# Thirteen more warming matmuls in the cross-attention stage of an attention and FFN kernel

## The chip, the cores and the metric

The kernel runs on the eight cores of one Trainium2 chip. Each core takes one of the eight batch elements and does the whole computation for it; the cores exchange nothing. The metric is the device time of the slowest core in microseconds, as the median of several executions.

## What is computed

Per core the input is 256 tokens of 256 features and a context of the same shape. The first stage is cross attention with 16 heads of 16 features; the second is a small two-layer transformer with local attention. Cut to the part around the change:

```
x = x + xattn(layernorm(x), ctx, ctx)          # 16 heads of 16 features
x = x + ffn(layernorm(x))                      # 2 layers: local attention, gated FFN

def xattn(q, k, v):
    qh, kh, vh = heads(q @ wq + bq), heads(k @ wk + bk), heads(v @ wv + bv)
    probs = softmax(einsum('bhqd,bhkd->bhqk', qh, kh) / 4, axis=-1)
    return merge(einsum('bhqk,bhkd->bhqd', probs, vh))
```

## The kernel before

The order of the work is written out by hand: for each engine a list of stages (the table `CROSS` for the cross attention, `LAYER` for each of the two layers) is walked once, and an engine does its stages strictly in that order, waiting on semaphores where a stage needs a result. The stages of the cross attention that matter here, with the lines at which they appear in the profile:

- The 16 heads stand in four groups of four. Each head has its features in a slot of 32 partitions, so the four heads of a group use the four row strips of the TensorE array, 32 rows each, side by side.
- `max_scores g` (L576) makes the raw scores of a group, four heads and two query halves, only to find each query's maximum. VectorE reduces each head's scores (`take`, L1018). ScalarE lays the maxima out (`spread`, L806), TensorE transposes them (`turn_max`, L584, full-height transposes), ScalarE copies the result out of the accumulator (`low_max`, L811), and VectorE forms the row of maxima (`row_max`, L1023). `turn_max` and its partners run three times: 0 for groups 0 and 1, 1 for group 2, 2 for group 3.
- `scores g, k` (L600 and L602) makes the scores of a group again, transposed, for key half k: for each of the four heads a product with the high part of the keys, one with the low part (L600), and one that subtracts the maxima (L602). All are 32 rows high.
- `cross_exp i` (L817) on ScalarE takes the exponential of head i's scores, both halves.
- `weigh_values g` (L614) multiplies a group's weights by the values: 16 matmuls of 128 rows and 32 columns. `copy_out` (L821) on ScalarE, `turn_out` (L622) on TensorE and `attend` on VectorE finish a group.
- After the last group the second layer norm follows, and its result y (`norm_y`, L990) starts the two layers (`turn_y`, L630).
- `warm` (L526) issues matmuls of a zero tile of 128 rows and 512 columns in bf16 into an accumulator bank that no stage of the cross attention uses. Nobody waits for them; they stand in TensorE's list wherever the table has them. The last number of an entry is how many; the others are only a label here.

TensorE's accumulators are eight banks. Seven of them go round in the order in which TensorE's list asks for them, and a stage that takes a bank waits for whoever reads the previous contents. Two such hand-overs matter: head 5's `scores` takes the bank that `cross_exp 3` frees, and heads 9 to 11 take those that `cross_exp` 4 to 6 free. `weigh_values 0` stands in TensorE's list directly behind `turn_max 2`, and that waits for ScalarE's `spread 2`, which stands in ScalarE's list behind `cross_exp 4`.

Of the kernel before, what the change touches and what calls it, by code (L numbers as in the profile page):

```python
# [115 lines left out]
def laid_out(given):  # L116
# [26 lines left out]
    for c in range(2):  # L143
# [15 lines left out]
CROSS = {  # L159
    "PE": [  # L160
        ("warm", 0, 17), ("keys", 0), ("keys", 1), ("turn_x",), ("keys", 2), ("queries", 0), ("queries", 1), ("max_scores", 0), ("keys", 3),
        ("queries", 2), ("max_scores", 1), ("queries", 3), ("xvalues",), ("max_scores", 2), ("warm", 3, 3), ("turn_max", 0), ("warm", 5, 2),
        ("scores", 0, 0), ("scores", 0, 1), ("max_scores", 3), ("turn_max", 1), ("scores", 1, 0), ("scores", 1, 1),
        ("turn_max", 2), ("weigh_values", 0), ("scores", 2, 0), ("scores", 2, 1), ("weigh_values", 1), ("turn_out", 0), ("scores", 3, 0), ("scores", 3, 1),
        ("turn_out", 1), ("weigh_values", 2), ("warm", 10, 2), ("turn_out", 2), ("weigh_values", 3), ("warm", 11, 2), ("turn_out", 3), ("warm", 12, 12)],
    "ACT": [
# [1011 lines left out]
```

## Time and profile before

| | us |
|---|---|
| median of 3 executions | 150.7 (150.53 to 151.09) |
| the profiled execution, its own time | 150.5 |
| span of its slowest core (core 1), first to last instruction | 148.7 |
| spans of all cores | 147.0 to 148.7 |
| TensorE busy in the span | 128.8 (87%) |
| ScalarE, VectorE, GpSimd busy | 85.8, 79.3, 64.0 |

The span counts from the first to the last instruction of a core; the execution's own time holds 1.8 us around it. Busy time of TensorE counts a matmul from its start to its modelled end, so it says nothing of how much of the array is at work. A clock column gives the share of TensorE's full speed that the chip granted: 1.00 is 2.4 GHz, 0.50 is 1.2 GHz.

### The profile page before, as it was taken

How to read it: one execution, taken by the hardware profiler on the slowest of the kernel's cores; microseconds unless marked ns; L12 is line 12 of the kernel's file. 1: busy time of each engine (PE TensorE's matmuls, PEld its weight loads, DVE VectorE, ACT ScalarE, POOL GpSimd, SP SyncE). 2: the span in 40 equal slices, each digit the busy share in tenths (PEclk: the TensorE clock that was granted, in tenths of full speed). 3: DMA queues.
4: the chain of work that ended last, by engine and by line, in shares of the span. 5: the costliest groups of instructions: out<-in, count | busy, mean ns of one | idle time of the engine just before them, and what ended most of it. 6: DMA issues, size and time to landing. Idle time of an engine off the chain costs nothing. (4 is left out here: it accounts for less than half of the span.)

```text
span 148.7 us, 2806 instructions; the slowest of 8 cores (147.0 to 148.7 us)
## 1 busy us (share of the span) xinstructions
PE 128.8 (87%) x932; PEld 94.1 (63%) x932; DVE 79.3 (53%) x259; ACT 85.8 (58%) x308; POOL 64.0 (43%) x62
## 2 busy tenths in 40 slices
PE   6758897789898999679988999999967898989992
PEld 2246573445443986457774899579835586769980
DVE  0524896720565199889317324217987961642502
ACT  4016366774911697699852767549958986243520
POOL 3213019993007899700002599976991000200600
PEclk9999999857999999999999999999999999999998
DMA  3868999970008547300000000020000000000002
GB/s 102 206 235 234 305 286 300 367 304 2 9 0 289 174 126 171 126 0 4 0 2 0 0 4 0 0 70 2 2 0 4 2 0 4 0 0 0 4 0 71
DMA packets 5992, 12.66 MB, mean 85 GB/s; under 512 B 606, under 2 KB 2138, under 8 KB 5978
## 3 DMA queue, kind: packets, MB, share of 16 engines
q1 hardware_dynamic: 5690, 12.14, 26.3%
q10 hardware_dynamic: 288, 0.34, 0.8%
q8 instruction: 8, 0.13, 0.3%
q14 instruction: 6, 0.05, 0.1%
HBM read 11.69 MB, written 0.26 MB: 80 GB/s over the span
## 5 line engine op out<-in xcount | busy, mean ns | idle before, releaser
L909 POOL TENSOR_TENSOR rstd<-veps,mhalf 128x1 f32<-128x1 f32 x8 | 4.5, 570 | 47.1 <-DVE veps L987 37.0
L930 POOL TENSOR_TENSOR wqkv_lo<-wqkv_landed,wqkv_hi 128x1024 fp32r<-128x1024 f32 x6 | 14.2, 2381 | 12.0 <-ACT wqkv_hi L798 11.9
L526 PE MATMUL ps<-warmer 128*128 128x512 bf16 x54 | 15.6, 415 | 1.2 <-DVE warmer L976 1.2
L853 ACT ACTIVATE xprobs<-xprobs,nm 128x128 f32<-128x128 f32 (+1 forms) x32 | 14.3, 452 | 3.9 <-DVE nm L1088 3.7
L952 POOL TENSOR_TENSOR rnorm<-ssq,mhalf 128x8 f32<-128x8 f32 x8 | 14.1, 1763 | 0.7
L933 POOL TENSOR_TENSOR w_lo<-w_landed,w_hi 128x768 fp32r<-128x768 f32 (+1 forms) x8 | 13.3, 1684 | 0.2
L1088 DVE CUSTOM_DVE_ANT_0 xprobs<-ps,late,rnorm 128x128 f32<-128x128 f32 (+1 forms) x32 | 11.9, 413 | 0.9 <-PE ps L677 0.5
L1132 DVE SCALAR_TENSOR_TENSOR wkq<-ps,late,gates 128x256 f32<-128x256 f32 (+1 forms) x12 | 5.6, 482 | 12.2 <-ACT gates L890 12.2
L817 ACT ACTIVATE xprobs<-ps 128x512 f32<-128x512 f32 x16 | 8.8, 604 | 5.1 <-PE ps L602 5.1
L760 PE MATMUL ps<-w,wkq 128*128 128x256 f32 (+1 forms) x48 | 11.1, 383 | 0.0
L890 ACT ACTIVATE gates<-ps,late 128x256 f32<-128x256 f32 (+1 forms) x12 | 5.6, 474 | 8.8 <-PE ps L749 7.7
L1018 DVE TENSOR_REDUCE nmax<-ps 128x2 f32<-128x512 f32 x16 | 10.2, 683 | 0.8 <-PE ps L576 0.8
L749 PE MATMUL ps<-zThi,w_hi 128*128 128x256 f32 x44 | 9.4, 287 | 1.0 <-ACT zThi L884 1.0
L686 PE MATMUL ps<-early,xprobs 128*128 128x128 f32 x48 | 8.1, 284 | 2.3 <-DVE xprobs L1098 2.1
L760 PEld LDWEIGHTS ps<-w,wkq 128*128 128x128 f32 (+1 forms) x48 | 8.8, 189 | 1.7 <-issue 0.7
L642 PE MATMUL ps<-wqkv_hi,yThi 128*128 128x256 f32 (+1 forms) x40 | 9.2, 312 | 0.6 <-issue 0.6
L526 PEld LDWEIGHTS ps<-warmer 128*128 128x128 bf16 x54 | 5.2, 105 | 7.2 <-issue 3.6
L716 PE MATMUL ps<-wo,oT 128*128 128x128 f32 x64 | 8.9, 281 | 1.0 <-ACT oT L864 1.0
L749 PE MATMUL ps<-zTlo,w_hi 128*128 128x256 f32 x44 | 9.3, 288 | 0.0
L642 PE MATMUL ps<-wqkv_hi,yTlo 128*128 128x256 f32 (+1 forms) x40 | 9.1, 309 | 0.0
L1098 DVE TENSOR_SCALAR xprobs<-xprobs,part 128x128 f32<-128x128 f32 (+1 forms) x32 | 8.8, 317 | 0.6
L835 ACT ACTIVATE sq<-ps 128x64 f32<-128x64 f32 x32 | 6.6, 275 | 4.1 <-PE ps L642 4.1
(126 smaller groups left out, 320.1 us busy)
## 6 DMA issues: line engine op xcount, KB each, us to landing
wqkv_landed<-in_wqkv SPq DMA_DIRECT2D x6, 512.0 KB, 5.8
w_landed<-in_w SPq DMA_DIRECT2D x2, 768.0 KB, 9.4
w<-in_w SPq DMA_DIRECT2D x2, 768.0 KB, 17.1
w_landed<-in_w SPq DMA_DIRECT2D x2, 640.0 KB, 10.9
wo<-in_wo SPq DMA_DIRECT2D x2, 512.0 KB, 15.9
late<-in_late SPq DMA_DIRECT2D x1, 976.0 KB, 11.2
wkq<-in_wk SPq DMA_DIRECT2D x1, 512.0 KB, 7.9
wkq<-in_wq SPq DMA_DIRECT2D x1, 512.0 KB, 9.5
```

What stands on the lines that cost most here:

```text
L526: pe.matmul(bank.psum[at][:, :], warmer[:, 0:P], warmer[:, :], start=True, stop=True)
L642: mm = pe.matmul(to, yT[part][:, d, at:at + P], wqkv[w][:, d, columns], start=(e == 0 and d == 0), stop=(e == 2 and d == KD - 1))
L716: mm = pe.matmul(bank("out_shifted", l)[:, t * D + d * P:t * D + (d + 1) * P], oT[:, pr, at:at + P], wo[l][:, pr, d * P:(d + 1) * P], star ...
L749: mm = pe.matmul(bank("hidden", l, g)[:, a * N:(a + 1) * N], w1[l][w][:, d, at:at + P], zT[part][:, d], start=(e == 0 and d == 0), stop=(e ...
L760: mm = pe.matmul(bank("down", l)[:, t * D:(t + 1) * D], u[rows, g, t * P:(t + 1) * P], w2[l][rows, g, :], start=(g == 0 and t == 0), stop= ...
L817: act.activation(xprobs[:, i % X_SLOTS, :], bank("scores", i)[:, :], ACT.Exp, scale=XD ** -0.5).then_inc(done["cross_exp"].sem, 1)
L853: last = act.activation(probs[:, i, at], probs[:, i, at], ACT.Exp, scale=-1.0, bias=nm[:, i, t:t + 1], accum_out=total[:, i, t:t + 1])
L930: pool.tensor_tensor(lo, raw, hi.bitcast(F32), ALU.subtract).then_inc(done["low_w"].sem, 1)
L933: last = pool.tensor_tensor(lo[:, d], raw[:, d], hi[:, d].bitcast(F32), ALU.subtract)
L952: pool.tensor_tensor(rnorm[:, c, hf].rearrange("p t h -> p (t h)"), ssq[:, c, hf], mhalf[:, :], ALU.pow).then_inc(done["power"].sem, 1)
L1018: dve.tensor_reduce(nmax[:, :, i], bank("max_scores", i)[:, :].rearrange("p (t k) -> p t k", t=T), AX_X, ALU.max, negate=True).then_inc(do ...
L1088: last = dve.tensor_tensor_reduce(probs[:, i, at], bank("local", l, i)[:, at], mask[:, at], rnorm[:, Q, i // HF, t, i % HF:i % HF + 1], BI ...
```

## The change

Two entries of `warm` get longer and five new ones are put into TensorE's list. Nothing is removed, no other engine's list changes, and no wait is added.

```diff
     "PE": [
...
-        ("queries", 2), ("max_scores", 1), ("queries", 3), ("xvalues",), ("max_scores", 2), ("warm", 3, 3), ("turn_max", 0), ("warm", 5, 2),
-        ("scores", 0, 0), ("scores", 0, 1), ("max_scores", 3), ("turn_max", 1), ("scores", 1, 0), ("scores", 1, 1),
+        ("queries", 2), ("max_scores", 1), ("queries", 3), ("xvalues",), ("max_scores", 2), ("warm", 3, 4), ("turn_max", 0), ("warm", 5, 4),
+        ("scores", 0, 0), ("scores", 0, 1), ("warm", 6, 2), ("max_scores", 3), ("warm", 7, 2), ("turn_max", 1), ("warm", 8, 3), ("scores", 1, 0), ("warm", 9, 1), ("scores", 1, 1), ("warm", 9, 2),
         ("turn_max", 2), ("weigh_values", 0), ("scores", 2, 0), ("scores", 2, 1), ("weigh_values", 1), ("turn_out", 0), ("scores", 3, 0), ("scores", 3, 1),
```

The entries sum to 13 more matmuls: one more at 3, two more at 5, and two, two, three, one and two at 6, 7, 8 and twice at 9.

The first place is on TensorE from the last products of `scores 0` to the first of `scores 1`. Before:

```order
L602 MATMUL ps<-mrow,sel 128x256 x4
L576 MATMUL ps<-khi,qs 128x256 x8
L584 MATMUL ps<-early,spread_max 128x128 x2
L600 MATMUL ps<-qs,khi 128x256 x4
L600 MATMUL ps<-qs,klo 128x256 x4
```

In the changed kernel (the tile `warmer` is that of the warming matmuls):

```order
L602 MATMUL ps<-mrow,sel 128x256 x4
L526 MATMUL ps<-warmer 128x512 x2
L576 MATMUL ps<-khi,qs 128x256 x8
L526 MATMUL ps<-warmer 128x512 x2
L584 MATMUL ps<-early,spread_max 128x128 x2
L526 MATMUL ps<-warmer 128x512 x3
L600 MATMUL ps<-qs,khi 128x256 x4
L600 MATMUL ps<-qs,klo 128x256 x4
```

Two warming matmuls now stand ahead of `max_scores 3`, two ahead of `turn_max 1`, and three ahead of `scores 1`.

The second place is on TensorE from the middle of `scores 1` (the end of key half 0) to the first weighing. Before:

```order
L602 MATMUL ps<-mrow,sel 128x256 x4
L600 MATMUL ps<-qs,khi 128x256 x4
L600 MATMUL ps<-qs,klo 128x256 x4
L602 MATMUL ps<-mrow,sel 128x256 x4
L584 MATMUL ps<-early,spread_max 128x128 x2
L614 MATMUL ps<-xprobs,va 32x256 x8
```

In the changed kernel:

```order
L602 MATMUL ps<-mrow,sel 128x256 x4
L526 MATMUL ps<-warmer 128x512
L600 MATMUL ps<-qs,khi 128x256 x4
L600 MATMUL ps<-qs,klo 128x256 x4
L602 MATMUL ps<-mrow,sel 128x256 x4
L526 MATMUL ps<-warmer 128x512 x2
L584 MATMUL ps<-early,spread_max 128x128 x2
L614 MATMUL ps<-xprobs,va 32x256 x8
```

One warming matmul now stands between the two halves of `scores 1`, and two stand ahead of `turn_max 2`.

## Rows read from the trace of the kernel before

**Rows 1.** All cores: span and mean granted TensorE clock.

```profile
core 1: 148.7 us, clock 0.974
...
core 7: 147.0 us, clock 0.977
```

**Rows 2.** Core 1, warmers alone: stretch, us; PE, PEld busy (x); clock; DMA; GB/s.

```profile
26.00:28.00 2.00, 0.00 (x0) 0.00 (x0) 1.00 1.02 378
28.00:30.00 2.00, 0.00 (x0) 0.00 (x0) 0.58 1.01 363
```

**Rows 3.** Core 5, the same view.

```profile
28.00:30.00 2.00, 0.00 (x0) 0.00 (x0) 1.00 0.97 335
30.00:32.00 2.00, 0.00 (x0) 0.00 (x0) 0.53 1.03 428
```

**Rows 4.** Core 1, TensorE in time: start, us, what, count, [idle before <-releaser].

```profile
23.30 0.44 PE L584 MATMUL ps<-early,spread_max 128*128 128x128 f32 x2 [0.30 <-ACT spread_max L806]
23.57 0.59 PE L526 MATMUL ps<-warmer 128*128 128x512 bf16 x2
24.96 0.78 PE L600 MATMUL ps<-qs,khi 32*128 32x256 f32 x4 [0.80 <-DVE mrow L1023]
...
26.07 0.28 PE L602 MATMUL ps<-mrow,sel 32*128 32x256 bf16 x1
26.56 0.86 PE L576 MATMUL ps<-khi,qs 32*128 32x256 f32 x7 [0.16 <-DVE nmax L1018]
27.65 0.44 PE L584 MATMUL ps<-early,spread_max 128*128 128x128 f32 x2 [0.23 <-ACT spread_max L806]
...
29.14 0.58 PE L600 MATMUL ps<-qs,khi 32*128 32x256 f32 x3 [0.46 <-ACT xprobs L817]
...
31.55 0.69 PE L584 MATMUL ps<-early,spread_max 128*128 128x128 f32 x2 [0.71 <-ACT spread_max L806]
32.17 1.94 PE L614 MATMUL ps<-xprobs,va 128*32 128x256 f32 x16
34.04 0.59 PE L600 MATMUL ps<-qs,khi 32*128 32x256 f32 x4
...
35.46 1.07 PE L614 MATMUL ps<-xprobs,va 128*32 128x256 f32 x16
...
38.39 0.44 PE L622 MATMUL ps<-early,oT 128*128 128x128 f32 x2
38.76 1.07 PE L614 MATMUL ps<-xprobs,va 128*32 128x256 f32 x16
```

**Rows 5.** Core 1, ScalarE in time.

```profile
28.12 0.48 ACT L811 ACTIVATE mlow<-ps,early 128x256 bf16<-128x256 f32 x1
28.50 0.59 ACT L817 ACTIVATE xprobs<-ps 128x512 f32<-128x512 f32 x1
30.67 0.60 ACT L817 ACTIVATE xprobs<-ps 128x512 f32<-128x512 f32 x1 [1.58 <-PE ps L602]
31.16 0.34 ACT L806 ACTIVATE spread_max<-nmax 128x32 f32<-128x32 f32 x2
...
35.56 0.60 ACT L817 ACTIVATE xprobs<-ps 128x512 f32<-128x512 f32 x1 [2.23 <-PE ps L602]
```

**Rows 6.** Core 5, TensorE, then ScalarE, in time.

```profile
29.11 0.39 PE L600 MATMUL ps<-qs,khi 32*128 32x256 f32 x3 [0.56 <-ACT xprobs L817]
...
29.38 0.36 PE L600 MATMUL ps<-qs,khi 32*128 32x256 f32 x1
29.45 0.29 PE L602 MATMUL ps<-mrow,sel 32*128 32x256 bf16 x3
...
30.03 0.60 ACT L817 ACTIVATE xprobs<-ps 128x512 f32<-128x512 f32 x1 [0.97 <-PE ps L602]
```

**Rows 7.** The normalised y on VectorE, core 1, then core 7.

```profile
45.53 0.93 DVE L990 TENSOR_SCALAR y<-x,mv,rstd 128x256 f32<-128x256 f32 x2 [0.24 <-POOL rstd L909]
...
43.86 0.94 DVE L990 TENSOR_SCALAR y<-x,mv,rstd 128x256 f32<-128x256 f32 x2 [0.25 <-POOL rstd L909]
```

## The prediction

> **What bounds the kernel now.** I read the spans of the cores first, then the granted clock, then TensorE, ScalarE and VectorE in order of time on the slowest core. The slowest core spans 148.7 us, and its mean clock is 0.974 where it could be 1.000 [rows 1]: TensorE ran at half speed somewhere. The stretches say where. On core 1 the clock is 1.00 up to 28 us and falls inside the next two microseconds [rows 2]; the drop is the stretch of `scores 1`, `turn_max 2`, `weigh_values 0` and `scores 2`. Those two rows count the warming matmuls alone, and there are none. The last ones before the fall are the two at 23.57, over by 24.16 [rows 4]. Core 5, which does the same work at the same time to within 0.03 us (compare 29.11 with 29.14 in [rows 6] and [rows 4]), still has its full clock from 28 to 30 us and loses it only behind 30 us [rows 3]. So the fall isn't tied to one instruction. What both have ahead of it is several microseconds in which TensorE did nothing but 32-row matmuls and two transposes, with idle gaps between.
>
> What the half clock costs is to be seen where others wait for TensorE. ScalarE waited 1.58 us for `cross_exp 4` and 2.23 us for `cross_exp 8`, both times for the scores of line 602 [rows 5]. Between the two, the weighing took 1.94 us, and the same sixteen matmuls for later groups, at full clock, 1.07 [rows 4]. So in this stretch TensorE ends the waits, at a speed that it need not have.
>
> Does time won here reach the end? Core 7 has its y at 43.86 us and ends at 147.0, core 1 at 45.53 and 148.7 [rows 1, 7]: 103.1 and 103.2 us remain behind y on both. Nothing later is held to a fixed moment within these 1.7 us.
>
> **The change part by part, on core 1's times.** A warmer's pitch comes from the two that take 0.59 us [rows 4]: about 0.38 of that is the last one's latency, so they start 0.21 to 0.22 apart. With a matmul of line 602 half as wide (256 columns in bf16 for 512), I take half of that, 0.11, for what such a one still occupies.
>
> *The one more at 3 and the two more at 5* cost nothing. TensorE idles 0.30 us ahead of `turn_max 0`, waiting for ScalarE's maxima, and 0.80 ahead of `scores 0`, waiting for VectorE's row [rows 4]; 0.22 and 0.43 fit in. Were the cover gone they would cost just that, but neither ScalarE nor VectorE hangs on the clock yet there.
>
> *The two at 6* start at 26.07 + 0.11 = 26.18 and end at 26.61. Seven of the eight matmuls of `max_scores 3` started at 26.56, and the piece runs to 27.42 because its later ones wait again. I take 0.00 and keep 0.10 as the upper bound.
>
> *The two at 7* stand behind that piece. Its last matmul must leave the array: 27.42 less a latency of about 0.28 gives a start at 27.14, plus 0.21 is 27.35; two warmers end at 27.79 and `turn_max 1` starts at about 27.82 for 27.65. That is on the path: its result ends at 28.09 and ScalarE's `low_max 1` follows at 28.12, `cross_exp 3` behind it at 28.50, whose end at 29.09 frees the bank for which `scores 1` waits at 29.14 [rows 4, 5]. Cost 0.17; below, 0.00 if the handover hides them; above, 0.43, both exposed.
>
> *The three at 8* end near 28.8 at full clock and `scores 1` can't go on before 29.14 + 0.17 = 29.31: nothing.
>
> *The one at 9* splits `scores 1`. On core 5, at full clock, this group ran undisturbed: from 29.11 to ScalarE's start at 30.03, 0.92 us for core 1's 30.67 - 29.14 = 1.53 [rows 4 to 6]. But there head 4's second half had begun at 29.38, ahead of the other heads' last products of the first half at 29.45. The warmer covers all rows, so it must let these finish (29.45 + 0.11), takes 0.22, and with 0.04 for the handover the second half starts at about 29.82: 0.44 later. Bounds: 0.22, its pitch alone, and 0.66, a latency of 0.38 and the 0.28 of the matmul ahead.
>
> So `cross_exp 4` starts at 29.31 + 0.92 + 0.44 = 30.67, just as before: the warmers eat up what the clock gives in `scores 1`.
>
> *The two at 9 behind it* last 0.43 us in a gap of 0.71 [rows 4] ahead of `turn_max 2`; nothing.
>
> *The clock.* From here the gain is whole. `spread 2` ends at 31.50 as before [rows 5], and `turn_max 2` starts at 31.55. At full clock the weighing follows a pair of transposes by 38.76 - 38.39 = 0.37 us, for 0.62 here, and the next matmuls can start 1.00 behind its own start (1.07 less the overlap of 0.07 by which 34.04 lies inside 32.17 + 1.94) [rows 4]. That gives 31.92 and 32.92 for `scores 2`; its banks are free, since `cross_exp 6` ends near 32.5. From there to `cross_exp 8` I take core 5's 0.92 plus 0.10, as no head has a head start: 33.94 for 35.56 [rows 5]. ScalarE is ready by then: its wait of 2.23 began at 33.33, when `cross_exp 7` was over. The bounds of these steps are 0.10 to each side. Behind `cross_exp 8` the clock was back already, the order is the same, and the wait of 2.23 shrinks to 0.6.
>
> The sum: 35.56 - 33.94 = 1.62 us less, 147.1 us of span, where core 7 stands today with 147.0. Against the profiled execution's own 150.5 us that is **148.9 us**. That execution lies 0.2 under the median of 150.7; the before varies with the moment of the fall, which the changed kernel wouldn't have, so I add nothing. With every bound at its best the gain is 1.62 + 0.17 + 0.22 + 0.10 = 2.1, at its worst 1.62 - 0.10 - 0.26 - 0.22 - 0.10 = 0.9: 148.4 to 149.6 us for this case.
>
> **Does the clock hold?** It is the step on which all rests. After the change, the longest stretch with neither warmer nor weighing is from the end of those at 5 (24.4) to the first at 6 (26.2), 1.8 us. Later today, 2.2 us between two weighings (that of 35.46 is over at 36.53, the next starts at 38.76, and both take the short 1.07) hold only 32-row matmuls and transposes, and the clock stays [rows 4]. So I expect it to hold on every core.
>
> The trace alone doesn't say whether it is idle time or the kind of matmul that lets the clock fall. Idle gaps ahead of the fall on core 1 are 0.80, 0.16, 0.23 and, at the edge, 0.46 us [rows 4]. The Trainium skill, "TensorE: Matmul & The Clock Gate", section "Why this matters for your kernels", puts falls in mid-kernel down to long idle gaps between bursts; by that alone the short gaps here would not be the cause, and filling them would save nothing: the first rival below, 151.5 us. The same page, section "A second HAM failure mode: psum-queue depth-cycling", tells of a kernel whose many short idles between groups let the clock go to and fro; by that, filling them helps, and the sum stands.
>
> **The rivals.**
>
> *The clock falls anyway, as early as now.* Decides if the gate wants something else than what a warmer of zeros gives. Then the warmers run at half speed on the path: 0.17 at `turn_max 1`; three of 0.43 at 8 instead of 0.22, which end 0.1 behind the freed bank; one at 9 with its handover, twice 0.44 less what hides, 0.7. Together 1.0: 151.5 us, slower. For it speaks that warmers stood at 23.57 and the fall still came 4 us later; against it, that they had stopped by 24.16, and that neither core of the two fell while they ran [rows 2 to 4].
>
> *It falls later*, behind the last warmer, because weighing and scores are too thin without help. Then `scores 1` is as worked out, the 1.6 us of the later steps are not won, and `scores 3` can fall into the half clock too, up to 0.6 more (1.53 less 0.92): 150.5 to 151.1 us. Against it stand the 2.2 us named above.
>
> *The clock holds, but the handovers between strips and whole array are dearer*: 0.61 was set down for 7 and 9; at 1.5 the gain is 0.7 and the time 149.8 or more, no measurable change. Nothing in the rows shows a warmer directly ahead of 32-row matmuls that were ready, so this stays open.
>
> *The gain is given back behind y*, to a transfer that comes too late: 150.5. Core 7's y at 43.86 speaks against it.
>
> **How the numbers follow.** My chances: the forecast 0.78, falls anyway 0.07, falls later 0.07, dear handovers 0.05, given back 0.03. Half a percent, 0.75 us, is about what a measurement tells from no change here. Faster by more than that, under 149.95, takes the forecast and a bit of the dear handovers: 0.80. Within it: falls later, the rest of the handovers, given back: 0.12. Slower, above 151.45: falls anyway, with a little of falls later: 0.08. The range takes the forecast's own 148.4 to 149.6 and reaches a little past it on either side, 148.3 to 149.8; what lies beyond holds less than 2 in 10.
>
> **What would show it.** The granted clock is 1.00 from 4 us on to the end of the last stage on all cores, with a mean near 1.00; the weighing at about 31.9 takes 1.07 us; `turn_max 1` starts 0.1 to 0.2 later, `cross_exp 4` within 0.2 of 30.67, `cross_exp 8` at 33.9 and y at 43.9. Wrong would be a clock of 0.50 anywhere between 24 and 40 us, or a `cross_exp 4` beyond 31.2.

## The result and the profile after

| | before | changed |
|---|---|---|
| median of 4 executions, us | 150.89 (150.53 to 151.34) | 149.20 (148.66 to 149.65) |
| ratio, with its 95% interval | | 0.9885 [0.9838, 0.9931] |
| profiled execution, its own time, us | 150.5 | 149.65 |
| span of its slowest core (core 1 both times), us | 148.7 | 147.8 |

The change makes the kernel 1.15% faster, clear of no change by the interval; 148.9 us was predicted.

The clock first. The spans and mean granted clocks of all cores after the change, to be set beside [rows 1]:

```profile
core 1: 147.8 us, clock 0.997
...
core 7: 147.1 us, clock 1.000
```

Six cores show 1.000 over the whole span; 0.997 and 0.999 on cores 1 and 5 come from a fall behind 145 us, with the last instructions. Core 1 in stretches of 2 us (stretch, TensorE busy and instructions, clock, DMA share, GB/s), where [rows 2] had 0.58:

```profile
26.00:28.00 2.00, 2.00 (x32) 1.00 1.04 384
28.00:30.00 2.00, 1.91 (x16) 1.00 0.95 311
30.00:32.00 2.00, 1.75 (x26) 1.00 1.03 421
32.00:34.00 2.00, 1.88 (x34) 1.00 0.24 98
```

TensorE on core 1 in order of time (start, us, what, idle before and who ended it), the rows that answer to [rows 4]. In this execution `scores 0` started at 25.44 us, 0.48 later than in the one before the change, since the loads ahead of it came later; so what counts below is the distance to that start.

```profile
25.44 0.78 PE L600 MATMUL ps<-qs,khi 32*128 32x256 f32 x4 [0.36 <-DVE mrow L1023]
...
26.76 0.60 PE L526 MATMUL ps<-warmer 128*128 128x512 bf16 x2
27.29 0.60 PE L576 MATMUL ps<-khi,qs 32*128 32x256 f32 x8
27.82 0.60 PE L526 MATMUL ps<-warmer 128*128 128x512 bf16 x2
28.27 0.38 PE L584 MATMUL ps<-early,spread_max 128*128 128x128 f32 x2
28.48 0.81 PE L526 MATMUL ps<-warmer 128*128 128x512 bf16 x3
...
29.93 0.40 PE L602 MATMUL ps<-mrow,sel 32*128 32x256 bf16 x4
30.26 0.39 PE L526 MATMUL ps<-warmer 128*128 128x512 bf16 x1
30.58 0.39 PE L600 MATMUL ps<-qs,khi 32*128 32x256 f32 x4
...
31.14 0.61 PE L526 MATMUL ps<-warmer 128*128 128x512 bf16 x2
32.12 0.44 PE L584 MATMUL ps<-early,spread_max 128*128 128x128 f32 x2 [0.38 <-ACT spread_max L806]
32.49 1.07 PE L614 MATMUL ps<-xprobs,va 128*32 128x256 f32 x16
33.49 0.39 PE L600 MATMUL ps<-qs,khi 32*128 32x256 f32 x4
```

And ScalarE on core 1, for [rows 5]:

```profile
28.68 0.47 ACT L811 ACTIVATE mlow<-ps,early 128x256 bf16<-128x256 f32 x1
29.06 0.59 ACT L817 ACTIVATE xprobs<-ps 128x512 f32<-128x512 f32 x1
31.24 0.60 ACT L817 ACTIVATE xprobs<-ps 128x512 f32<-128x512 f32 x1 [1.60 <-PE ps L602]
...
34.52 0.60 ACT L817 ACTIVATE xprobs<-ps 128x512 f32<-128x512 f32 x1 [0.62 <-PE ps L602]
```

The weighing takes 1.07 us for 1.94, and ScalarE's wait ahead of `cross_exp 8` is 0.62 for 2.23, while the one ahead of `cross_exp 4` is as long as it was. Set down from the start of `scores 0`, on core 1, in us:

| | before | predicted | measured after |
|---|---|---|---|
| `turn_max 1` | 2.69 | 2.86 | 2.83 |
| `cross_exp 3` | 3.54 | 3.71 | 3.62 |
| `cross_exp 4` | 5.71 | 5.71 | 5.80 |
| `turn_max 2` | 6.59 | 6.59 | 6.68 |
| `cross_exp 8` | 10.60 | 8.98 | 9.08 |
| y | 20.57 | 18.95 | 19.03 |

All eight cores now agree in this stretch to 0.02 us (`cross_exp 8` at 9.08 or 9.09 on each); before, they lay between 10.19 and 10.90, as the clock fell at moments from 2.9 to 5.2 us behind that start. The y of core 1, for [rows 7]:

```profile
44.47 0.93 DVE L990 TENSOR_SCALAR y<-x,mv,rstd 128x256 f32<-128x256 f32 x2 [0.25 <-POOL rstd L909]
```

Behind y remain 103.3 us, for 103.2 before: what was won in front reaches the end.

### The profile page after: what moved, and what is told of

Its sections match the earlier page's. It is cut to its first block and busy times, and to the rows that moved or that the text cites. A ratio compares the mean times of both kernels' runs of the same rounds, so it can differ in the third digit from the quotient of the medians.

```text
span 147.8 us, 2832 instructions; the slowest of 8 cores (145.2 to 147.8 us)
## 1 busy us (share of the span) xinstructions
PE 130.7 (88%) x945; PEld 94.4 (64%) x945; DVE 79.2 (54%) x259; ACT 85.4 (58%) x308; POOL 64.1 (43%) x62
## 5 line engine op out<-in xcount | busy, mean ns | idle before, releaser
L526 PE MATMUL ps<-warmer 128*128 128x512 bf16 x67 | 20.6, 432 | 1.2 <-DVE warmer L976 1.2
L526 PEld LDWEIGHTS ps<-warmer 128*128 128x128 bf16 x67 | 6.5, 109 | 9.1 <-issue 5.3
L1018 DVE TENSOR_REDUCE nmax<-ps 128x2 f32<-128x512 f32 x16 | 10.2, 682 | 0.9 <-PE ps L576 0.9
```

The costliest lines, as they stand in the source:

```text
L526: pe.matmul(bank.psum[at][:, :], warmer[:, 0:P], warmer[:, :], start=True, stop=True)
L1018: dve.tensor_reduce(nmax[:, :, i], bank("max_scores", i)[:, :].rearrange("p (t k) -> p t k", t=T), AX_X, ALU.max, negate=True).then_inc(do ...
```

## The experiments

My theory: the warmers keep the clock up, that alone brings the gain, and two of the seven groups, the one at 7 and the one in the middle of `scores 1`, take part of it back because they stand on the path. The rivals: that it is filled idle time, of whatever kind, that keeps the clock; that the handovers aren't the price; that the first measurement met a lucky phase.

The experiments ran on three other chips; on two of them the kernel before takes 152.5 us (medians of 7 and of 11). Ratios are taken on one chip. The expectations name some whole times by the first chip's level, and those came out higher. Two things blur the whole times there: the start of `scores 0` moves with the loads (22.8 to 25.4 us over all cores and runs here, and 26.8 on one core whose clock also stood at 0.50 from 10.7 us on), and late stretches at a reduced clock come and go (last section). The distances from the start of `scores 0` don't depend on either, and the verdicts rest on them. The diffs below show of a long line only the part that changes.

**Without the warmer in the middle of `scores 1`.**

```diff
-("scores", 1, 0), ("warm", 9, 1), ("scores", 1, 1), ("warm", 9, 2),
+("scores", 1, 0), ("scores", 1, 1), ("warm", 9, 2),
```

> The changed kernel without the one warmer between the two halves of scores 1. Times are from the start of scores 0, which moves with the loads from execution to execution: cross_exp 4 starts 5.71 us behind it before the change and 5.80 after, cross_exp 8 10.60 and 9.08. Theory (the warmers hold the clock, and the middle one costs two handovers between whole array and strips, 0.62 us on the path): the clock stays 1.00, cross_exp 4 comes at 5.2, cross_exp 8 at 8.45, the time is 0.6 us under the changed kernel's. Rival (the loss in scores 1 is not that warmer's, the group is slow there for another reason): cross_exp 4 stays at 5.6 or more. Rival (each warmer is needed): the clock falls, cross_exp 8 beyond 10.

TensorE on core 1 of this run, where the first row is the start of `scores 0`:

```profile
24.66 0.78 PE L600 MATMUL ps<-qs,khi 32*128 32x256 f32 x4 [0.36 <-DVE mrow L1023]
...
27.49 0.38 PE L584 MATMUL ps<-early,spread_max 128*128 128x128 f32 x2
...
29.26 0.29 PE L602 MATMUL ps<-mrow,sel 32*128 32x256 bf16 x3
29.30 0.37 PE L600 MATMUL ps<-qs,khi 32*128 32x256 f32 x3
```

ScalarE there, `cross_exp 4` and `cross_exp 8`:

```profile
29.84 0.60 ACT L817 ACTIVATE xprobs<-ps 128x512 f32<-128x512 f32 x1 [0.97 <-PE ps L602]
...
33.12 0.60 ACT L817 ACTIVATE xprobs<-ps 128x512 f32<-128x512 f32 x1 [0.62 <-PE ps L602]
```

`cross_exp 4` came at 29.84 - 24.66 = 5.18 and `cross_exp 8` at 8.46, as expected, on all eight cores within 0.02, at full clock there. So that one warmer costs 0.62 us. The time, 150.16 us (ratio to before 0.986 [0.9825, 0.9895]), doesn't show it: the changed kernel itself, on a chip where the kernel before takes the same, gave 150.14 (below), where 0.6 between the two were expected. By the stage the gain is shown; by the whole time it isn't.

**Without that one and without the two at 7.**

```diff
-("warm", 6, 2), ("max_scores", 3), ("warm", 7, 2), ("turn_max", 1), ("warm", 8, 3), ("scores", 1, 0), ("warm", 9, 1), ("scores", 1, 1), ("warm", 9, 2),
+("warm", 6, 2), ("max_scores", 3), ("turn_max", 1), ("warm", 8, 3), ("scores", 1, 0), ("scores", 1, 1), ("warm", 9, 2),
```

> The changed kernel without the warmer between the halves of scores 1 and without the two at 7 ahead of turn_max 1; ten warmers less three are left. Theory: turn_max 1 starts 2.69 us behind scores 0 as before the change (2.83 with the two), cross_exp 4 at 5.1, cross_exp 8 at 8.4; the clock stays 1.00; the time is 0.7 us under the changed kernel's, 148.4 to 148.5. Rival (the two at 7 cost nothing, something else delays turn_max 1): 2.83 stays. Rival (too few are left): the clock falls on some cores and cross_exp 8 comes beyond 10 there.

Core 3 of this run, TensorE (the start of `scores 0`, `turn_max 1`), then ScalarE (`cross_exp 4` and `cross_exp 8`):

```profile
24.52 0.78 PE L600 MATMUL ps<-qs,khi 32*128 32x256 f32 x4 [0.36 <-DVE mrow L1023]
...
27.20 0.44 PE L584 MATMUL ps<-early,spread_max 128*128 128x128 f32 x2 [0.23 <-ACT spread_max L806]
...
29.61 0.60 ACT L817 ACTIVATE xprobs<-ps 128x512 f32<-128x512 f32 x1 [0.97 <-PE ps L602]
...
32.89 0.60 ACT L817 ACTIVATE xprobs<-ps 128x512 f32<-128x512 f32 x1 [0.62 <-PE ps L602]
```

`turn_max 1` came 2.68 behind the start of `scores 0`, `cross_exp 4` at 5.09 and `cross_exp 8` at 8.37, on all cores within 0.02, the clock at 1.00 in the stretch. So the two at 7 cost 0.15 at `turn_max 1`, of which 0.09 is left at `cross_exp 4`. The time is 149.95 us, ratio 0.9840 [0.9814, 0.9866], 0.2 under the changed kernel's 150.14 where 0.7 were expected; again the stage shows the gain and the whole time doesn't.

**Three in the middle instead of one.**

```diff
-("scores", 1, 0), ("warm", 9, 1), ("scores", 1, 1),
+("scores", 1, 0), ("warm", 9, 3), ("scores", 1, 1),
```

> The changed kernel with three warmers instead of one between the two halves of scores 1. Without any, cross_exp 4 came 5.18 us behind the start of scores 0, with one 5.80. Theory (one pitch of 0.216 us each, and a fixed 0.40 for the two handovers): 5.80 + 0.43 = 6.23, cross_exp 8 at 9.51, the clock 1.00 in this stretch. Rival (every warmer there costs the whole 0.62): 7.0. Rival (more in a row are hidden by the wait): 5.80.

`cross_exp 4` came at 6.23 or 6.24 on every core, and `cross_exp 8` at 9.51. The two more cost 6.23 - 5.80 = 0.43, so each warmer costs its pitch of 0.216 (the distance between two that follow each other), and 0.62 - 0.22 = 0.40 is a fixed price of going from 32-row matmuls to whole-array ones and back. Where it lies is seen on core 0:

```profile
27.77 0.39 PE L602 MATMUL ps<-mrow,sel 32*128 32x256 bf16 x4
28.10 0.82 PE L526 MATMUL ps<-warmer 128*128 128x512 bf16 x3
28.85 0.39 PE L600 MATMUL ps<-qs,khi 32*128 32x256 f32 x4
```

From the first warmer's start to the scores behind the third there are 0.75 us, 0.65 for three pitches and 0.10 on top; the four matmuls of line 602 start between 27.77 and about 27.88 (0.39 less one's 0.28) and the warmer 0.21 behind the last, by unrounded times, not the 0.04 after which the next 32-row matmul starts without one (29.26, 29.30 in the first experiment's rows). These are 0.17 and 0.10; the rest, 0.13, fits the head start that one head loses, some 0.11 in the first experiment's trace.

**The warmers 32 rows high instead of 128.** The added 13 use one row strip of the array and fill the same time.

```diff
+        def warm_strip(_, count):
+            for _ in range(count):
+                pe.matmul(bank.psum[WARM][:, :], warmer[0:SLOT, 0:P], warmer[0:SLOT, :], start=True, stop=True)
...
-("warm", 6, 2), ("max_scores", 3), ("warm", 7, 2), ("turn_max", 1), ("warm", 8, 3),
+("warm_strip", 6, 2), ("max_scores", 3), ("warm_strip", 7, 2), ("turn_max", 1), ("warm_strip", 8, 3),
...
```

> The 13 added warmers are made 32 rows high instead of 128, in the same places, with the same 512 columns, so that they fill the same idle time for as long; the five old ones stay whole. Theory that the kind of matmul decides (32-row matmuls hold the clock hardly or not): the clock falls to 0.50 somewhere between 26 and 31 us for some 6 us on most cores, cross_exp 8 comes 10.2 to 11 us behind scores 0, the time is 150.5 to 151.5. Rival, that filled idle time decides: the clock stays 1.00, cross_exp 8 comes at about 9.0, the time is 149.

Five of eight cores fell, with `cross_exp 8` at 11.2 to 12.0; on the other three the clock held, with `cross_exp 8` at 8.61. The time of the one execution was 152.5. The same kernel once more:

> The 13 strip warmers once more, since the moment of the fall differs from core to core and from execution to execution. Theory that the kind of matmul counts: the clock falls to 0.50 between 25 and 31 us on 3 to 8 cores of eight (5 the first time), cross_exp 8 comes beyond 10 us behind scores 0 there and at 8.6 on the others. Rival, that filled idle time decides and the first look was bad luck: at most one core falls.

Four of eight fell, nine of sixteen in all; the one execution took 151.5. So 32-row warmers neither fail on every core nor hold the clock as whole ones do, which held it on all sixteen cores of two runs. The chip doesn't explain it: on that of the first strip run, five of eight fell with the strips and none of sixteen in the two runs without the middle warmer above. Nor does idle time: here is TensorE over the first 4 us of the stretch, on core 4 of the first strip run, which fell just behind them, at 28.8 us, and on core 3 of the run without the middle one and the two at 7, which didn't (stretch, busy and instructions, clock, DMA share, GB/s):

```profile
24.53:28.53 4.00, 3.99 (x42) 1.00 0.99 336
```

```profile
24.52:28.52 4.00, 3.76 (x40) 1.00 1.01 342
```

Each core of the strip runs idled 0.01 us in these 4 us, each of the eight in the other run 0.23. Where the clock held, `cross_exp 8` came at 8.61, for 9.08 with whole warmers, so a strip warmer on the path is cheaper (`cross_exp 4` at 5.33 for 5.80).

**Three whole ones in the stretch.**

```diff
-("warm", 6, 2), ("max_scores", 3), ("warm", 7, 2), ("turn_max", 1), ("warm", 8, 3), ("scores", 1, 0), ("warm", 9, 1), ("scores", 1, 1), ("warm", 9, 2),
+("warm", 6, 1), ("max_scores", 3), ("turn_max", 1), ("warm", 8, 1), ("scores", 1, 0), ("scores", 1, 1), ("warm", 9, 1),
```

> Only the three early ones and one whole warmer each at 6, at 8 and behind scores 1: six of the 13, three of them in the stretch; most of the idle time stays unfilled, far more than with the 13 strip warmers, of which five cores of eight fell. Theory that the kind of matmul counts, and not the filled idle time: the clock holds on more cores than there, at least six of eight, and cross_exp 8 comes there at 8.4. Rival, that filled idle time decides: it falls on at least as many, five or more.

> The six whole warmers, three of them in the stretch, once more. Theory: 0 to 2 cores fall (2 the first time), each for one short stretch of some 3.4 us, with cross_exp 8 at 9.4 there and 8.37 on the others. Rival, that filled idle time decides: as many fall as with the 13 strips, or more.

Two of eight fell the first time, two the second: four of sixteen, for nine with the strips, and for none where there were ten or more whole ones. (The times of the single executions were 150.8 and 149.8; the one with three in the middle took 152.4.) The first two cores fell for one short stretch and had `cross_exp 8` at 9.4, as expected; the second two stayed at half clock twice as long and had it at 10.4, which I hadn't expected. On all others `cross_exp 8` came at 8.37. The warmers on core 4 of the first run, whose clock fell at 27.9 us:

```profile
22.23 1.03 PE L526 MATMUL ps<-warmer 128*128 128x512 bf16 x4
24.93 0.39 PE L526 MATMUL ps<-warmer 128*128 128x512 bf16 x1
26.57 0.38 PE L526 MATMUL ps<-warmer 128*128 128x512 bf16 x1
```

Between them lie 1.67 and 1.25 us, and 1.0 to the fall. Two sets of rows speak on idle time. The first is core 4 of the first run with strip warmers, the second core 0 of the first run with three whole ones (TensorE alone; columns as above):

```profile
26.00:28.00 2.00, 2.00 (x16) 1.00 0.97 345
28.00:30.00 2.00, 1.81 (x27) 0.71 1.00 358
```

```profile
26.00:28.00 2.00, 1.47 (x20) 1.00 1.04 355
28.00:30.00 2.00, 1.18 (x25) 1.00 1.00 361
30.00:32.00 2.00, 2.00 (x49) 1.00 0.10 40
```

The core that was busy without a gap for 2 us fell in the next two; the one that idled 1.35 us between 26 and 30 us kept its clock. So filled idle time alone doesn't decide; what the added matmuls of the second have and those of the first lack is the whole height. Four strips at once in place of a whole warmer, which would have told height from the amount of work in all rows together, wasn't tried.

**Only the three early ones.**

```diff
-("scores", 0, 0), ("scores", 0, 1), ("warm", 6, 2), ("max_scores", 3), ("warm", 7, 2), ("turn_max", 1), ("warm", 8, 3), ("scores", 1, 0), ("warm", 9, 1), ("scores", 1, 1), ("warm", 9, 2),
+("scores", 0, 0), ("scores", 0, 1), ("max_scores", 3), ("turn_max", 1), ("scores", 1, 0), ("scores", 1, 1),
```

> Of the 13 only the three that stand ahead of scores 0 (one more at 3, two more at 5), where they cost nothing. Theory (the clock needs warmers in the stretch itself): it falls as before, at the same place or up to some 3 us later, cross_exp 8 comes 10.2 to 10.9 us behind scores 0, the time is 150.3 to 151. Rival (a store of activity ahead of the stretch is enough): the clock stays 1.00, cross_exp 8 comes at 8.4 with no warmer on the path, the time is 148.3.

All eight cores fell, 3.0 to 5.6 us behind the start of `scores 0`, and `cross_exp 8` came at 10.2 to 10.7. The warmers alone on core 3 (TensorE and its weight loads, then the clock):

```profile
24.00:26.00 2.00, 1.01 (x4) 0.28 (x3) 1.00 1.03 357
26.00:28.00 2.00, 0.00 (x0) 0.00 (x0) 1.00 0.97 333
28.00:30.00 2.00, 0.00 (x0) 0.00 (x0) 0.59 1.04 323
```

152.28 us against 152.45: nothing is won by the part of the change that stands ahead of the stretch.

**The changed kernel again.** Nothing is edited.

> The changed kernel itself, beside the others on one chip. Theory: cross_exp 8 at 9.08 behind scores 0 on every core, 1.0 to 1.2 percent under the kernel before. Rival (the first measurement met a lucky phase of the clock): some cores fall between 24 and 34 us, and cross_exp 8 comes beyond 10 there.

No core fell in the stretch, `cross_exp 8` at 9.07 or 9.08 on all eight: with the first profile sixteen of sixteen. 150.14 us, ratio 0.9851 [0.9815, 0.9886]; 1.0 to 1.2% was expected. The gain is no luck of phase.

**The weighing ahead of `turn_max 2`.** The experiments say that a warmer is best where it is free; this one asks whether other whole-height work does as well. `weigh_values 0` is such work and is ready early, since of ScalarE's results it waits for `cross_exp 3` alone.

```diff
-("warm", 6, 2), ("max_scores", 3), ("warm", 7, 2), ("turn_max", 1), ("warm", 8, 3), ("scores", 1, 0), ("warm", 9, 1), ("scores", 1, 1), ("warm", 9, 2),
-("turn_max", 2), ("weigh_values", 0), ("scores", 2, 0), ("scores", 2, 1),
+("warm", 6, 2), ("max_scores", 3), ("turn_max", 1), ("warm", 8, 3), ("scores", 1, 0), ("scores", 1, 1), ("weigh_values", 0),
+("turn_max", 2), ("scores", 2, 0), ("scores", 2, 1),
```

> The version without the warmers at 7 and in the middle of scores 1, and with weigh_values 0 moved ahead of turn_max 2, where it takes the place of the two warmers: 128-row work that is needed anyway fills the wait. Theory: cross_exp 4 at 5.1 behind scores 0 as without the move, weighing 0 from 5.1, turn_max 2 at 6.1 instead of 6.0, scores 2 waits for cross_exp 6 until 6.95, cross_exp 8 at 7.9 (8.37 without the move, 9.08 in the changed kernel, 10.6 before); the clock stays 1.00 here; the time is 1.1 to 1.2 us under the changed kernel's and 2.7 under that of before. Rival (ScalarE's own work is the bound, or the later turn_max 2 delays low_max 2 and cross_exp 7): cross_exp 8 stays at 8.4.

TensorE on core 4 of this run:

```profile
24.15 0.78 PE L600 MATMUL ps<-qs,khi 32*128 32x256 f32 x4 [0.36 <-DVE mrow L1023]
...
29.24 1.07 PE L614 MATMUL ps<-xprobs,va 128*32 128x256 f32 x16
30.24 0.44 PE L584 MATMUL ps<-early,spread_max 128*128 128x128 f32 x2
30.61 0.87 PE L600 MATMUL ps<-qs,khi 32*128 32x256 f32 x4
```

ScalarE there, from `cross_exp 4` on:

```profile
29.24 0.60 ACT L817 ACTIVATE xprobs<-ps 128x512 f32<-128x512 f32 x1 [0.97 <-PE ps L602]
...
29.97 1.07 ACT L817 ACTIVATE xprobs<-ps 128x512 f32<-128x512 f32 x2
...
31.28 1.33 ACT L817 ACTIVATE xprobs<-ps 128x512 f32<-128x512 f32 x2
```

`cross_exp 7` and `cross_exp 8` now stand in one row, which lasts 1.33 where two without a wait take 1.07 (29.97): ScalarE still waits 0.11 us for line 602 there, for 0.62 in the changed kernel. `scores 2` starts at 30.61 and gets the last of its banks only when `cross_exp 6` is over, at 29.97 + 1.07 = 31.04; from there to `cross_exp 8` are 0.97 us, as from `cross_exp 3` to `cross_exp 4`. `cross_exp 8` came at 7.86 and y at 17.82 (19.03 in the changed kernel), on all eight cores alike, the clock at 1.00 in the stretch. Of the 1.22 us won at `cross_exp 8`, 0.71 come from leaving out the warmers at 7 and in the middle (9.08 to 8.37, above) and 0.51 from the move. Whether the clock would have held without the two last warmers and without the move wasn't tested. It is the fastest version: 149.41 us (148.74 to 150.12), ratio to before 0.9796 [0.9758, 0.9833], where the changed kernel on the same chip had 0.9851. The medians lie 0.7 us apart, and 1.1 to 1.2 were expected; the stage gives the whole 1.2, and where the rest went isn't settled; the executions of this version alone lie 1.4 us apart.

## Why the prediction was right, and where it was off

*The clock holds.* This was the step on which all rested, and it held: 1.00 on all cores from 24 to 40 us. The ground I gave for it, that the longest stretch without warmer or weighing shrinks to 1.8 us, under the 2.2 that pass later, doesn't carry it: with three whole ones no such stretch of the stage ahead of a fall was longer than 1.7 us, and four of sixteen cores fell. So in this step there was luck: that these thirteen are enough is measured and doesn't follow from what I argued. What the experiments show is that warmers in the stretch are needed (eight of eight fell without), and that three there are too few.

*Idle time or the kind of matmul.* I left this open, with two sections of the Trainium skill against each other. The Trainium skill, "TensorE: Matmul & The Clock Gate", section "A second HAM failure mode: psum-queue depth-cycling", lays such falls to short idles between groups. The traces agree that short idles go with them, but with the strips core 4 fell after 0.20 us of idle in 4, and a core with three whole ones held its clock through 1.35, so here the idles aren't the whole of it. The Trainium skill, "TensorE: Matmul & The Clock Gate", section "Why this matters for your kernels", warns of long idle gaps between bursts. The clock fell here with no idle over 0.80 us ahead of it [rows 4], so long gaps aren't what let it fall. Of the four gaps that I counted ahead of the fall on core 1, the last, 0.46 us, lies behind it: the clock there fell between 28.25 and 28.50 us, and that gap begins at 28.68. What decides beside idle time, the height or the amount of work, stays open.

*The later steps*, where the gain lies: `turn_max 2` to the weighing 32.49 - 32.12 = 0.37, predicted 0.37; the weighing to `scores 2` 1.00 for 1.00; `scores 2` to `cross_exp 8` 34.52 - 33.49 = 1.03 for 1.02.

*The warmers at 3, 5, 6, 8 and the last two* cost nothing, as worked out: `max_scores 3` ended no later, and `turn_max 2` still waits 0.38 for ScalarE.

*The two at 7* were set too high by the end of it: 0.14 at `turn_max 1` for 0.17, but 0.08 at `cross_exp 3` for 0.17. With TensorE at work until the transposes start, the pair took 0.38 us instead of 0.44, which gave 0.06 back.

*The one in the middle of `scores 1`* was the other mis-sized term: 0.44 set down, 0.62 measured, inside its bound of 0.66. I had the lost head start and the wait for the strips, but took 0.11 for what line 602 still occupies and 0.04 for the handover; they are 0.21 and 0.10. The rival of dearer handovers had a true mechanism at a smaller price than it needed.

So the sum gave 1.62 us and the stage 1.52; that they lie so close is partly luck, since one term was 0.09 too high and the other 0.18 too low. By the experiments the clock is worth 10.60 - 8.37 = 2.23 us on core 1, and the change gives 0.71 of it back at two places. The span's gain was only 0.9 us in the one profiled execution, mostly because the loads were 0.48 later there; the medians have 1.7.

## What to carry to other kernels

If the granted clock falls in a stretch of small matmuls, ask first whether whole-height work can be put into the waits there; useful work that is ready early (here a weighing) beats a warmer. A warmer belongs ahead of a stage that waits for another engine longer than the warmer lasts; between two groups of row-strip matmuls that are ready, it cost its pitch, 0.22 us, and 0.40 for the handovers and a lost head start. And measure such an edit from a mark inside the stage: loads and later changes of the clock moved the whole time by more than the step was worth.

## What the runs showed of the hardware that I had not expected

On the chips of the experiments the clock shows a third level. Core 4 of the first experiment (TensorE alone), long behind the changed stretch:

```profile
52.00:54.00 2.00, 2.00 (x12) 0.90 0.82 258
54.00:56.00 2.00, 2.00 (x12) 0.81 0.78 213
```

It stands at 0.81 from about 53 to 58 us, and so do cores 5, 6 and 7 within half a microsecond, while core 2 shows 1.00 from 54 to 56. Such stretches, here or near 90 and 141 us, are in all ten runs of the experiments, in that with the three early warmers alone too, and in neither profile of the first chip. Where they stand, up to 105.3 us remain behind y (105.6 on two cores that also stood at 0.50 for 3.4 us near 113), for 103.0 to 103.4 on the first chip; that moves whole times there by more than the steps tested. The Trainium skill, "TensorE: Matmul & The Clock Gate", section "Seeing it yourself", tells of a limiter that takes a whole die to 13/16 of the clock once three of its cores run dense matmuls; the level and the four cores at once agree with it. That it takes a whole die doesn't always hold here: in the same run cores 0 and 1 stood at 0.81 from about 90 to 105 us and cores 2 and 3 never did (their mean clocks are 0.999 and 1.000). In all ten runs the cores went down in pairs, 0 and 1, 2 and 3 and so on, 0.2 us apart on their own time lines.

The other surprise is how exactly the stage repeats once the clock holds: within 0.02 us on sixteen cores of two chips, where it lay 0.7 us apart before.
